# A Fourier-layer tower: convolution on sixteen fp32 array tiles, row transforms as split fp32r products

### What is the reference?

```python
def _L0_tok_ref(coords, fc0_w, fc0_b, sw0, cw0, cb0, ...):      # coords 64 x 64 x 64 x 3
    x = transpose(coords @ fc0_w + fc0_b)                       # 32 channels
    for sw, cw, cb in four layers:
        x1 = irfft2(mix(rfft2(x)[:20, :20], sw))                # spectral part, 20 x 20 modes
        x2 = einsum('bchw,oc->bohw', x, cw) + cb                # 1x1 convolution, 32 x 32
        x = gelu(x1 + x2)
    x = gelu(x @ fc1_w + fc1_b)                                 # 32 -> 64
    return x @ fc2_w + fc2_b                                    # 64 -> 1
...
# then attention, expert and attention layers on 64-wide tokens (not touched by the change)
```

### What does the change do?

The convolution is done once per unit: for each of 4 image groups j and each of 4 images i, a 32 x 32 fp32 matmul on rows 32i and columns 32j of the array, into bank i; so a bank now holds one image of all four groups. There are four such banks, and `cols` and `fc1` share banks with other stages. The splits before the convolution are gone. A transposed bank is now read twice by VectorE, to a high and a low fp32r part, and the row transform is three fp32r products of them. The order of the stages, the constant loads, the layout of the input planes and the number of filling products change with it.

```diff
-WARM_BEFORE_SPECTRA, WARM_BEFORE_TABLES = 25, 14
+WARM_BEFORE_SPECTRA, WARM_BEFORE_TABLES = 9, 3
...
-        for n in range(UNITS * GROUPS):
...
+        yield layer, "conv", 0, 0
         yield layer, "warm", 1, WARM_BEFORE_TABLES
+        for u in range(UNITS):
+            for g in range(GROUPS):
+                yield layer, "z", u, g
+                if last and u >= 1:
+                    if g == 0 and u >= 2:
+                        yield layer, "fc2", u - 2, 0
+                    yield layer, "fc1", u - 1, g
+            if not last:
+                for g in range(GROUPS):
+                    if u >= 1 and g != 1:
+                        yield layer, "rows", u - 1, max(g - 1, 0)
+                    yield layer, "pix", u, g
+                if u >= 1:
+                    yield layer, "rows", u - 1, 3
+            if u + 1 < UNITS:
+                yield layer, "conv", u + 1, 0
...
     def _(pe):
...
                 elif kind == "warm":
                     for n in range(b):
-                        pe.matmul(p_banks[a][:, :], conv_r[:, 0, 0:128], conv_r[:, 0, :], start=True, stop=True)
+                        pe.matmul(p_banks[a][:, 0:4 * WIDE], ident[:, :], spec_c[:, :, :, :], start=True, stop=True)
                 elif kind == "conv":
-                    at = Z_AT[(layer, "z", a, b)]
-                    pe.wait_ge(z_emptied, q * Z_USES + at + 1)
-                    pe.wait_ge(x_split, q * Z_USES + at + 1)
-                    for k, (data, weight) in enumerate(PRODUCTS):
-                        lhs, rhs = conv_r[:, weight, 128 * layer:128 * layer + 128], XS[:, at % 2, data, :]
...
-                        mm = pe.matmul(z_banks[at % 2][:, :], lhs, rhs, start=(k == 0), stop=False)
-                    mm.then_inc(convolved, 1)
+                    pe.wait_ge(z_emptied, q * Z_USES + GROUPS + Z_AT[(layer, "z", a, 0)])
...
+                    for j in range(GROUPS):
+                        for i in range(4):
+                            rows = slice(32 * i, 32 * i + (J if layer == 0 else CH))
+                            weights = conv0_w[rows, :] if layer == 0 else conv_w[rows, CH * layer:CH * layer + CH]
+                            pixels = X[rows, j, 4 * a:4 * a + 4, :].rearrange("p r w -> p (r w)")
+                            pe.matmul(z_banks[i][32 * j:32 * j + 32, :], weights, pixels, start=True, stop=False)
...
                 elif kind == "rows":
...
-                    pe.matmul(r_banks[ROWS_AT[stage] % 2][0:80, :], rows_c[:, 0:80], XT[:, a % 2, b, :], start=True, stop=True) \
-                      .then_inc(rows_filled, 1)
+                    for k, (data, table) in enumerate(PRODUCTS):
+                        mm = pe.matmul(r_banks[ROWS_AT[stage] % 2][0:80, :], rows_r[:, table, :], XT_halves[data][a % 2][:, b, :],
+                                       start=(k == 0), stop=(k == 2))
+                    mm.then_inc(rows_filled, 1)
...
     def _(dve):
...
-                if kind == "split":
...
-                    dve.tensor_copy(high, unit).then_inc(high_made, 1)
-                    dve.wait_ge(high_made, q * Z_USES + Z_AT[key] + 1)
-                    dve.tensor_tensor(low, unit, high, ALU.subtract).then_inc(x_split, 1)
...
                 elif kind == "pix":
-                    copy = dve.tensor_copy(XT[:, a % 2, :, 128 * b:128 * b + 128], bank[:, :].rearrange("p (r n) -> p r n", r=4))
+                    high, low = (x[a % 2].rearrange("p r (i g c) -> p r i g c", i=4, g=GROUPS)[:, :, :, b, :] for x in XT_halves)
+                    pixels = bank[:, :].rearrange("p (r i c) -> p r i c", r=4, i=4)
+                    dve.tensor_copy(high, pixels).then_inc(pix_high, 1)
+                    dve.wait_ge(pix_high, (q * FORWARD + layer) * (UNITS * GROUPS) + GROUPS * a + b + 1)
+                    copy = dve.tensor_tensor(low, pixels, high, ALU.subtract)
```

More of the change, by code:

```diff
@@ L44, in tower_stages @@
         if layer > 0:
-            yield layer, "split", 0, 0
-            yield layer, "conv", 0, 0
             yield layer, "warm", 0, WARM_BEFORE_SPECTRA
@@ L54, in tower_stages @@
                 yield layer, "cols", i - 2, 0
[L55 to L59, removed]
-        yield layer, "warm", 1, WARM_BEFORE_TABLES
-        for n in range(UNITS * GROUPS):
[L62 to L77, removed]
+        yield layer, "conv", 0, 0
+        yield layer, "warm", 1, WARM_BEFORE_TABLES
+        for u in range(UNITS):
[14 more added lines that the diff above has]
+                yield layer, "conv", u + 1, 0
         if last:
-            yield layer, "fc1", UNITS - 1, GROUPS - 1
+            yield layer, "fc2", UNITS - 2, 0
+            for g in range(GROUPS):
+                yield layer, "fc1", UNITS - 1, g
             yield layer, "fc2", UNITS - 1, 0
         else:
-            yield layer, "pix", UNITS - 1, GROUPS - 1
-            yield layer, "rows", UNITS - 2, 3
             for r in range(4):
@@ L104 @@
 FORWARD = LAYERS - 1
+PRODUCTS = ((0, 0), (0, 1), (1, 0))
 V_SLOTS = 5
-PRODUCTS = ((0, 0), (0, 1), (1, 0))
 def fourier_tables():
@@ L171, in tower @@
     W = sb("W", [128, PAIRS, KXM * CH])
+    with ExitStack() as under:
+        XT_low = [under.enter_context(nc.sbuf_tensor("XT_low0", [128, 4, 512], F32R))]
     XP = sb("XP", [128, GROUPS, J, 128])
@@ L175, in tower @@
     lift_w = sb("lift_w", [MODES * J, KYQ, 128])
-    lift_t = sb("lift_t", [128, 16])
-    conv0_w = room.enter_context(nc.sbuf_tensor("conv0_w", [128, 2, 128], F32R))
+    lift_t, conv0_w = sb("lift_t", [128, J]), sb("conv0_w", [128, CH])
+    rows_r = room.enter_context(nc.sbuf_tensor("rows_r", [128, 2, 80], F32R))
+    sb("unused", [128, 76])
     UT = sb("UT", [80, 2, 4, 512])
@@ L181, in tower @@
     X = sb("X", [128, GROUPS, 32, 2 * WIDTH])
+    with ExitStack() as under:
+        XT_high = under.enter_context(nc.sbuf_tensor("XT_high", [128, 2, 4, 512], F32R))
     XT = sb("XT", [128, 2, 4, 512])
-    XS = room.enter_context(nc.sbuf_tensor("XS", [128, 2, 2, 512], F32R))
-    conv_r = room.enter_context(nc.sbuf_tensor("conv_r", [128, 2, LAYERS * 128], F32R))
+    XT_low.append(room.enter_context(nc.sbuf_tensor("XT_low1", [128, 4, 512], F32R)))
+    XT_halves = ((XT_high[:, 0, :, :], XT_high[:, 1, :, :]), tuple(x[:, :, :] for x in XT_low))
+    conv_w = sb("conv_w", [128, LAYERS * CH])
     pix_t = sb("pix_t", [80, 128])
@@ L192, in tower @@
     SC = XT[0:MODES * J, 1, 0:2, 0:GROUPS * 80]
-    conv_w = H[:, 0, :]
-    z_banks = [room.enter_context(nc.psum_tensor(f"z_bank{i}", [128, 512], F32)) for i in range(2)]
-    h_banks = [room.enter_context(nc.psum_tensor(f"h_bank{i}", [128, 512], F32)) for i in range(2)]
+    z_banks = [room.enter_context(nc.psum_tensor(f"z_bank{i}", [128, 512], F32)) for i in range(GROUPS)]
     p_banks = [room.enter_context(nc.psum_tensor(f"p_bank{i}", [128, 512], F32)) for i in range(2)]
     r_banks = [room.enter_context(nc.psum_tensor(f"r_bank{i}", [128, 512], F32)) for i in range(2)]
+    cols_banks, h_banks = z_banks[2:4], r_banks
     consts_in, coords_in, planes_in, weights_in = sem("consts_in"), sem("coords_in"), sem("planes_in"), sem("weights_in")
-    cleared, ident_made, split_weights = sem("cleared"), sem("ident_made"), sem("split_weights")
-    xs_cleared = sem("xs_cleared")
+    cleared, ident_made, split_tables, pix_high = sem("cleared"), sem("ident_made"), sem("split_tables"), sem("pix_high")
     conv0_filled, conv0_made = sem("conv0_filled"), sem("conv0_made")
     p_filled, p_emptied = sem("p_filled"), sem("p_emptied")
-    z_filled, z_emptied, convolved = sem("z_filled"), sem("z_emptied"), sem("convolved")
+    z_filled, z_emptied = sem("z_filled"), sem("z_emptied")
     h_filled, h_emptied = sem("h_filled"), sem("h_emptied")
@@ L208, in tower @@
     rows_filled, rows_emptied = sem("rows_filled"), sem("rows_emptied")
-    small_begun, high_made, x_split, coords_used = sem("small_begun"), sem("high_made"), sem("x_split"), sem("coords_used")
+    small_begun, coords_used = sem("small_begun"), sem("coords_used")
     v_in = [sem("v_in0"), sem("v_in1")]
@@ L216, in tower @@
     y_stored, y_free = sem("y_stored"), sem("y_free")
+    quadrants = [slice(CH * i, CH * i + CH) for i in range(4)]
+    diagonals = [(conv_w[rows, :].rearrange("p (l n) -> p l n", l=LAYERS), d["conv_w"][rows, :, rows]) for rows in quadrants]
+    diagonals += [(lift_t[rows, :], d["lift_t"][rows, J * i:J * i + J]) for i, rows in enumerate(quadrants)]
     const_loads = [(rows_c[:, :], d["rows"]), (spec_c[:, :, :, :], d["spec"].rearrange("p (a b n) -> p a b n", a=2, b=2)),
                    (spec_t[:, :], d["spec_t"]), (cols_t[:, :], d["cols_t"]), (pix_t[:, :], d["pix_t"]),
-                   (conv_w, d["conv_w"].rearrange("p l n -> p (l n)")), (conv_b[:, :], d["conv_b"]),
-                   (lift_w[:, :, :], d["lift_w"].rearrange("p (q n) -> p q n", q=KYQ)), (lift_t[:, :], d["lift_t"]),
+                   (conv_b[:, :], d["conv_b"]),
```

(77 more changed lines are left out.)

### What did one profiled run look like?

How to read it: one execution, slowest core, us unless ns; L and a number is a source line. 1 busy time by engine, 2 the same in 40 slices (tenths; PEclk the granted TensorE clock), 3 DMA queues, 4 the chain that set the end, 5 groups by cost and what they waited for, 6 DMA issues and landing times.

```text
span 2998.6 us, 71443 instructions
## 1 busy us (share of the span) xinstructions
PE 2763.6 (92%) x27178; PEld 1857.3 (62%) x27178; DVE 1483.5 (49%) x2751; ACT 1076.7 (36%) x1758; POOL 584.4 (19%) x879
## 2 busy tenths in 40 slices
PE   7999999989999999999999998999999888878887
PEld 4757575557575755675756555657665466646664
DVE  3535454335454443454444434544544375677566
ACT  2424243624242445242433452424334522312231
POOL 1122223122222241222222412222224200000000
PEclk9999999989999999899999998999999999989998
DMA  6554543354545433555453335454533300000000
GB/s 157 120 134 108 142 103 113 74 134 101 139 105 144 100 108 75 138 102 147 99 144 92 112 76 142 97 143 98 150 92 107 82 8 1 1 9 1 1 1 8
DMA packets 177100, 277.93 MB, mean 93 GB/s; under 512 B 84497, under 2 KB 106529, under 8 KB 167025
## 3 DMA queue, kind: packets, MB, share of 16 engines
q1 hardware_dynamic: 89328, 197.16, 26.1%
q0 software_dynamic: 87424, 75.99, 11.1%
HBM read 113.23 MB, written 85.98 MB: 66 GB/s over the span
## 4 chain that ended last, share of the span: by engine, by line
PE 72%; DMA 10%; DVE 9%; issue 6%; ACT 3%; POOL 0%; SPq 0%; POOLq 0%; DVEq 0%; ACTq 0%
PE z_bank L430 14%; PE z_bank L419 12%; PE r_bank L442 8%; DMA T<-U 7%; PE h_bank L406 7%; PE h_bank L451 5%; PE r_bank L396 4%; PE p_bank L437 4%; PE p_bank L384 4%; PE p_bank L458 2%; PE d_bank L790 2%; DMA UT<-VS 2%; ACT X L480 1%; DVE stage L1162 1%; PE p_bank L373 1%
## 5 line engine op out<-in xcount | busy, mean ns | idle before, releaser
L480 ACT ACTIVATE X<-z_bank,conv_b 128x512 f32<-128x512 f32 x512 | 351.7, 687 | 692.1 <-PE z_bank L430 691.9
L430 PEld LDWEIGHTS z_bank<-pix_t,UT 80*128 80x128 f32 x4096 | 540.8, 193 | 62.5 <-issue 18.9
L430 PE MATMUL z_bank<-pix_t,UT 80*128 80x128 f32 x4096 | 548.2, 277 | 10.5 <-DMA UT<-VS 9.9
L546 DVE COPY XT<-p_bank 128x512 f32<-128x512 f32 x384 | 264.5, 691 | 521.2 <-PE p_bank L437 521.2
L302 POOL DMA_DIRECT2D T<-U x384 | 246.4, 642 | 982.2 <-ACT U L487 937.5
L442 PE MATMUL r_bank<-XT,rows_c 128*80 128x512 f32 x768 | 389.5, 595 | 1.9 <-DVE XT L546 1.9
L419 PE MATMUL z_bank<-XS,conv_r 128*128 128x512 f32 x1152 | 371.7, 431 | 20.1 <-ACT X L480 20.1
L526 DVE TENSOR_TENSOR XS<-X,XS 128x512 fp32r<-128x512 f32 (+1 forms) x512 | 352.8, 689 | 17.5
L477 ACT ACTIVATE VS<-h_bank 128x512 f32<-128x512 f32 x320 | 175.5, 595 | 517.7 <-PE h_bank L406 512.9
L524 DVE CAST XS<-X 128x512 fp32r<-128x512 f32 (+1 forms) x512 | 236.8, 463 | 140.8 <-PE z_bank L419 140.2
L437 PEld LDWEIGHTS p_bank<-ident,X 128*128 128x128 f32 x1536 | 190.2, 141 | 184.7 <-issue 184.7
(11 more groups left out here) (178 smaller groups left out, 2680.2 us busy)
## 6 DMA issues: line engine op xcount, KB each, us to landing
vd<-VS SPq DMA_DIRECT2D x320, 256.0 KB, 2.7
UT<-vd SPq DMA_DIRECT2D x112, 640.0 KB
T<-U POOLq DMA_DIRECT2D x384, 160.0 KB, 5.0
W<-in_spec_w SPq DMA_DIRECT2D x128, 200.0 KB, 10.2
UT<-VS POOLq DMA_DIRECT2D x320, 32.0 KB, 3.2
XP<-in_x_pix SPq DMA_DIRECT2D x4, 1024.0 KB, 10.0
X<-in_x_planes SPq DMA_DIRECT2D x16, 256.0 KB, 8.4
tok<-Y POOLq DMA_DIRECT2D x128, 8.0 KB, 1.9
```

The source lines that it names most:

```text
L430: mm = pe.matmul(zb[:, 128 * r:128 * r + 128], UT[:, a % 2, r, 128 * b:128 * b + 128], pix_t[:, :], start=False, stop=(r == 3))
L480: act.activation(X[:, b, 4 * a:4 * a + 4, :], z_banks[Z_AT[stage] % 2][:, :].rearrange("p (r w) -> p r w", r=4), ACT.Gelu, bias=conv_b[:, ...
L546: copy = dve.tensor_copy(XT[:, a % 2, :, 128 * b:128 * b + 128], bank[:, :].rearrange("p (r n) -> p r n", r=4))
```

### How long did it take before?

| | |
|---|---|
| median of 3 runs | 3004.04 us (3002.76 to 3008.7) |
| profiled execution, own time / span | 3000.48 / 2998.6 us |
| mean granted TensorE clock | 0.967 |
| busy share PE / DVE / ACT / POOL | 92% / 49% / 36% / 19% |
| share of the chain: PE, DMA, DVE | 72%, 10%, 9% |
| on the chain: table products L430, convolution L419, row transform L442 | 14%, 12%, 8% |
| on the chain: transfers of U to T | 7% |
| VectorE copy of a transposed bank (L546), mean | 691 ns |
| VectorE split of a group (L524, L526), means | 463 and 689 ns |

### What was predicted before the run?

The prediction took TensorE to work without a gap in the pixel stages of the layers transforming back. Gains of 106 us (forward) and 61 us (last), less about 3 us, gave 3004 - 164 = 2840 us, between 2775 and 2945.

### Faster or slower?

The kernel now needs 0.74% more time.

The changed kernel took 3031.66 us (median of 5, 3024.23 to 3042.35) beside 3008.7 us (3002.76 to 3014.02) for the kernel before: ratio 1.0074, 95% interval 1.004 to 1.0108. It is slower by about 0.7%.

A forecast was written before the change was run, and what follows sets the result against it.

The forecast's parts named there:

- The convolution: Pixel stage: sixteen small fp32 tiles, estimated at 1.1 us per unit if row quarters overlap, replace 3.1 us of convolution.
- The strongest way to the other side: Pixel stage: row quarters do not overlap, sixteen tiles take 3.7 us per unit, kernel 3100 us; slower given 0.11.
- A row transform in three fp32r products: Pixel stage: the row transform goes from 0.86 to 0.78 us per group, saving 0.3 us per unit.
- the constant loads at the start: Start of the kernel: more constant loads cost about 3 us, taken off the gain.
- The forward layers: Pixel stages of the forward layers: 1.1 us saved in each of 96 units, 106 us in all.
- the wait for U's transfer to T: Forward pixel stages: transfers landing after 11.96 us make shorter units wait for the buffer, so not all the gain arrives.
- VectorE's second operation: Pixel stage: two operations on each transposed bank, about 1.4 us with two banks; 0.5 us waiting per unit taken back.
- The last layer: Pixel stage of the last layer: 1.9 us saved in each of 32 units, 61 us in all.

### Why was the prediction wrong?

The prediction was a gain of 164 us, from 106 us in the pixel stages of the first three layers, 61 us in the last layer, less 3 us at the start. It was slower by about 23 us (3031.66 beside 3008.7 us, ratio 1.0074).

- **The convolution was priced rightly.** The estimate for the sixteen 32 x 32 fp32 tiles was 1.1 us per unit; they take 1.07, in place of 3.1. The strongest way to the other side, that the row quarters would not overlap, did not come. A row transform in three fp32r products takes 0.78 us, as forecast.
- **The step that failed: the sum counted the constant loads at the start and had no term for the input planes.** The change cuts this load of 1 MB per quarter by partitions: four transfers of four partitions each, in place of four of sixteen. It then takes 37 to 38 us in place of 9 to 10, at some 28 GB/s, and the stores of the mixed spectra (VS to vd), issued behind it on the same queue, land up to 28.45 us after their issue. ScalarE waits for the buffer that the store holds, TensorE for ScalarE, in every quarter: ScalarE's waits for these stores went from none to 74.8 us. The spectra stages of layer 0, whose products the change left as they were, grow from 158 to 232 us, +74 us. **This is the main cause of the measured outcome.** Shown from both sides: with the load cut in the same way, and nothing else changed, the old kernel went to 3067.03 us (ratio 1.0218, interval 1.0167 to 1.0269); without the load the changed kernel took 2973.89 us (ratio 0.9863, interval 0.9834 to 0.9891), and the stage about 160 us. That is still above the forecast's range (2775 to 2945 us), so this step was not the only one. Of transfers, the Trainium skill ("DMA: Bandwidth & Descriptors", "Why a DMA increments its semaphore by 16 and not by 1") states that a transfer is spread over the largest number of engines, up to 16, that divides the slowest dimension of both sides, which would be 4 of 16 here and 16 of 16 before. The trace agrees: the DMA share was 0.19 to 0.30 while little but the loads ran, where 4 of 16 would be 0.25, and 3.7 to 3.9 of the load's packets ran at a time, 14 to 15 before.
- **The forward layers: right in mechanism, wrong in size.** The forecast had 2.3 us of saved products in each unit, took off 0.5 for VectorE, and counted 1.1 of the 1.8 left, because the wait for U's transfer to T would take the rest. The 96 units gained 51 us and not 106, 0.5 us each: ScalarE's wait for U grew from 52 to 175 us. How much that wait would take was a guess without a sum; the transfer of 11.96 us on which it rested was one of the longest, where the median was 5.0. With a second set of U buffers the same stages gained 96 us against the kernel before, and the kernel took 2981.35 us (ratio 0.9927). The transfers land later too, 7.7 us after issue instead of 5.0. The change issues the four of a unit closer together; whether that is why was not tested.
- **VectorE's second operation does not set the time of the kernel as it stands.** The forecast took 0.5 us per unit for it, 48 us in all, and TensorE's transposes did wait 50.9 us for VectorE. But with the row transform put back to one product and one copy these waits fell to 3.1 us and the kernel took 3037.95 us (1.0121, 1.0088 to 1.0154), no faster: the wait for U stood in their place. With two sets of U buffers the transposes still waited 49.3 us for VectorE; what the second operation costs there was not tried.
- **The last layer: mis-sized, 22 us instead of 61.** The forecast gave 1.9 us for each of 32 units, for the convolution alone. The two unit lengths that the timelines show are 13.24 us before and 12.29 after, 0.95 less. The sixteen tiles save 2.1 us there, but each group's table products grow from 0.98 to 1.09 us, and two of the four fc1 steps from 1.06 to 1.44. And the new order leaves five groups' fc1 and two fc2 behind the last table product, where two fc1 and one fc2 stood before. From the last table products to the next quarter, before and after (timeline of TensorE):

```profile
593.47 1.16 PE L430 MATMUL z_bank<-pix_t,UT 80*128 80x128 f32 x8
604.67 1.73 PE L350 MATMUL p_bank<-rows_c,XP 128*128 128x96 f32 x11 [2.10 <-issue]
```
```profile
601.47 1.16 PE L437 MATMUL z_bank<-pix_t,UT 80*128 80x128 f32 x8
620.76 1.46 PE L353 MATMUL p_bank<-rows_c,XP 128*128 128x96 f32 x11 [2.10 <-issue]
```

11.2 us became 19.3, 8 us per quarter. Part of it is only moved: the first unit of the layer now has no fc1 in it.

The sum of the misses: 74 us for the planes, 55 in the forward pixel stages, 39 in the last layer, about 19 in the spectra of layers 1 to 3 with the filling products beside them, and 2 at the start. For the 19 the forecast had no term, and their cause is open. In rounded figures that is 189 us, against 188 between the forecast, 164 faster, and the 24 us by which the traces differ. Only without the planes' load and with two sets of U did the kernel come into the forecast's range, at 2901.03 us (ratio 0.965, interval 0.9576 to 0.9723). That is the kernel with the two largest costs out of the way; it leaves the load out, so it is not what a repaired kernel would take.

### What carries over to other kernels?

When a change moves data to other partitions, price the loads that put it there as new transfers, by their shape and not by their bytes, and look at what is queued behind them. When an engine on the chain gets faster, look for the buffer that one of its results waits in: here the transfers of U to T went from 7% of the chain to 22%, and ate half of the gain until there were two sets of buffers.

### What did the runs show of the hardware?

- Sixteen 32 x 32 fp32 matmuls of 512 columns, one on each pair of a row quarter and a column quarter of the array, take 1.07 us from start to start; a single fp32 product of 512 columns on 128 rows and 80 columns took 0.86.
- Four loads of 256 KB to four partitions each moved 20 to 37 GB/s from SyncE's queue, at a DMA share of 0.19 to 0.30; the whole load took 37 to 38 us. From GpSimd's queue the share was 0.83 to 0.91 and the rate still 45 to 49 GB/s (30 to 38 us); the whole load took 20 us, 13 to 14 packets ran at a time, and one took 4.8 us (median) in place of 2.4. So more busy engines alone do not make such a load fast; what makes a packet take twice as long there was not tried.
- While these loads ran from SyncE's queue, three quarters of the packets of the stores issued behind them on SyncE's queue ran too (480 of 640, for each 16 images), and the rest only when the loads were nearly through.
- With these loads on GpSimd's queue TensorE stood for 17 to 18 us in the midst of a group of products with no semaphore behind it, at the same instruction in every quarter. At that instruction the changed kernel stands too, for 1.3 us in the first quarter; the kernel before stands a few instructions later in such a group, for 5.13 us at the longest. Why is open.
- While TensorE stood idle in its wait for the stores (46 to 62 us), its granted clock was 0.50 (1.2 of 2.4 GHz).
